# A Mamba, feed-forward and attention kernel on eight cores: how the convolution's taps and the matrices are loaded, and the order of work

## The edit

The four taps of 256 channels come in as one row of 4 KB on partition 0, not as 512 KB on 128 partitions; a new step of PE multiplies it with a column of ones into two PSUM banks, and DVE takes it from there for WC. The queue now issues the row, the own tokens and the matrices of the fronts before the wait for the branch. The other matrices come after the feed-forward weights, and A.out and the group matrix wait for them. The order lists of all engines in both programs are rewritten; the heads of FIRST are shown.

```diff
--- before
+++ after
-MATS = [("ident", P), ("w_z", DI), ("w3", MT * D), ("w_xproj", DT * 104), ("w_out", DT * D), ("w_dt", DI), ("qw", D), ("kw", D), ("vw", D),
+MATS = [("ident", P), ("w_z", DI), ("w_xproj", DT * 104), ("w_dt", DI), ("w_out", DT * D), ("w3", MT * D), ("qw", D), ("kw", D), ("vw", D),
         ("ow", D), ("group", P)]
+FRONT_MATS = MAT_AT["w_dt"][1]
...
-COMMON = {"pe": "", "act": "", "dve": "C.cent C.pick", "pool": "C.mean C.eps C.one"}
+COMMON = {"pe": "", "act": "", "dve": "C.cent", "pool": "C.mean C.eps C.one"}
 FIRST = {
     "pe": """
-S.cent S.var C.warm4 S.px0 S.px1 C.warm2 M.cent S.pz1 S.pz0 C.warm6 S.xp C.warm1 S.dt0 S.dt1 C.warm4 M.var S.C M.px1 M.px0 M.pz1
-M.pz0 M.xp S.B M.dt0 M.dt1 N.px0 N.px1 N.pz1 N.pz0 N.xp A.B0 A.C0 S.sum A.B1 A.C1 N.dt1 N.dt0 A.B2 A.C2 S.out A.B3 A.C3 S.fm0
+S.cent C.taps S.var M.cent S.px1 S.px0 S.pz1 S.pz0 S.xp M.var S.dt1 S.dt0 S.B M.px1 M.px0 M.pz1 M.pz0 C.warm4 C.warm2 C.warm6
+M.xp M.dt0 C.warm1 M.dt1 C.warm4 S.C N.px1 N.px0 N.pz1 N.xp A.B0 A.C0 S.sum A.B1 A.C1 A.B2 N.pz0 N.dt1 A.C2 N.dt0 A.B3 A.C3
...
     "act": """
-S.sq S.ln C.aexp S.rs S.sx1 S.sx0 S.sz0 M.sq S.sz1 S.ab1 S.ab0 S.se M.ln M.rs S.sl C.rest0 M.sx1 C.rest1 M.sx0 M.sz1 C.rest2
-M.sz0 S.exps M.re0 M.ab0 M.ab1 C.rest3 M.re1 M.se M.sl N.sx1 N.sx0 N.sz1 N.sz0 A.dec0 A.cc0 A.dec2 A.dec1 A.cc1 N.re1 A.dec3
+S.sq C.aexp S.ln S.rs S.sx1 S.sx0 S.sz1 M.sq S.sz0 M.ln S.ab0 M.rs S.ab1 S.se S.sl M.sx1 C.rest0 M.sx0 M.sz1 M.sz0 S.exps
+C.rest1 C.rest3 M.re0 M.ab0 M.ab1 M.re1 M.se M.sl N.sx1 C.rest2 N.sx0 N.sz1 A.dec0 A.dec1 A.cc0 A.dec2 A.cc1 N.sz0 A.dec3 A.cc2
...
     "dve": """
-C.conv S.norm C.wh0 C.aneg S.bhi S.bdr S.blo C.wh1 C.wh2 M.norm S.re1 S.re0 S.dl S.dx S.sd1 S.sd0 C.wh3 M.bhi M.bdr M.blo S.su0
-S.su1 S.ss0 S.ss1 C.some M.dl S.sg1 S.sg0 M.dx N.bhi A.u0 N.blo A.scan0 N.bdr A.u1 A.keep0 S.y1 A.scan1 S.y0 A.u2 A.keep1 S.yz
+C.pick
+C.conv S.norm C.wh0 C.aneg S.bhi S.blo S.bdr C.wh1 S.re0 M.norm S.re1 S.dl C.wh2 S.sd1 S.sd0 C.wh3 S.dx S.su0 M.bdr M.bhi M.blo
+S.su1 S.ss0 S.ss1 M.dl S.sg1 S.sg0 M.dx N.bhi A.u0 N.bdr A.scan0 C.some A.keep0 A.u1 N.blo A.scan1 A.keep1 A.u2 S.y1 A.scan2
...
         WL = sb("WL", [P, NFMAT], f32r)
         C = sb("C", [P, NCOL])
         WC = sb("WC", [P, DC, DI])
+        taps_row = WC[0:1, :, :].rearrange("p k n -> p (k n)")
         w_in = sb("w_in", [P, DI])
         mean_w, cent_w, cgroup_w = sb("mean_w", [P, P]), sb("cent_w", [P, P]), sb("cgroup_w", [P, P])
         eps_col, one_col = sb("eps_col", [P, 1]), sb("one_col", [P, 1])
...
         ident_in, taps_in, wx_in, cols_in = sem("ident_in"), sem("taps_in"), sem("wx_in"), sem("cols_in")
-        mats_in, rep_in, role_in = sem("mats_in"), sem("rep_in"), sem("role_in")
+        mats_in, rest_in, rep_in, role_in = sem("mats_in"), sem("rest_in"), sem("rep_in"), sem("role_in")
         w_in_parts = [sem(f"w_part{k}_in") for k in range(WPARTS)]
         extra_in, own_in = sem("extra_in"), sem("own_in")
         stored, spec_stored = sem("stored"), sem("spec_stored")
...
         def _(sp):
             sp.dma_start(role_sb[:, :], role).then_inc(role_in, 16)
             sp.dma_start(M[:, 0:P], mats[:, 0:P]).then_inc(ident_in, 16)
+            sp.dma_start(taps_row, taps).then_inc(taps_in, 16)
             sp.dma_start(x_extra[:, :], extra).then_inc(extra_in, 16)
             sp.dma_start(C[:, :], cols).then_inc(cols_in, 16)
             sp.dma_start(w_in[:, :], w_x).then_inc(wx_in, 16)
+            sp.dma_start(x_own[:, :], own).then_inc(own_in, 16)
+            sp.dma_start(M[:, P:FRONT_MATS], mats[:, P:FRONT_MATS]).then_inc(mats_in, 16)
             sp.wait_ge(arrived, 4)
-            sp.dma_start(WC[:, :, :].rearrange("p k n -> p (k n)"), taps).then_inc(taps_in, 16)
-            sp.dma_start(x_own[:, :], own).then_inc(own_in, 16)
-            sp.dma_start(M[:, P:], mats[:, P:]).then_inc(mats_in, 16)
             for k in range(WPARTS):
                 sp.dma_start(staged[:, k * WPART:(k + 1) * WPART], fmats[:, k * WPART:(k + 1) * WPART]).then_inc(w_in_parts[k], 16)
+            sp.dma_start(M[:, FRONT_MATS:], mats[:, FRONT_MATS:]).then_inc(rest_in, 16)
             sp.dma_start(t_rep[0:NT, :], rep).then_inc(rep_in, 16)
             for k, h in enumerate(("A", "B")):
                 sp.wait_ge(*ROLES[0].V.after(h + ".fres1"))
...
                 def cgroup(_, k):
                     pool.wait_ge(ident_in, 16)
-                    pool.wait_ge(mats_in, 16)
+                    pool.wait_ge(rest_in, 16)
                     ended(pool.tensor_tensor(cgroup_w[:, :], mat("ident"), mat("group"), ALU.subtract), "T")
                 def kblk_(_, k):
...
                 def conv(_, k):
-                    dve.wait_ge(taps_in, 16)
+                    dve.wait_ge(*E.after("C.taps"))
                     dve.wait_ge(wx_in, 16)
-                    ended(dve.tensor_tensor(WC[:, :, :], WC[:, :, :], w_in[:, :].unsqueeze(1).broadcast_to([P, DC, DI]), ALU.mult), "C")
+                    wide = PS[:, 1:3, :].rearrange("p a (k n) -> p (a k) n", n=DI)
+                    ended(dve.tensor_tensor(WC[:, :, :], wide, w_in[:, :].unsqueeze(1).broadcast_to([P, DC, DI]), ALU.mult), "C")
                 def wh(_, k):
                     dve.wait_ge(w_in_parts[k], 16)
...
                     F = FRONT[f]
                     te.wait_ge(*S.after(f"{f}.sq"))
                     ended(mm(bank(F.banks[1], 0, F.wide), mean_w[:, :], F.mr[:, :]), f)
+
+                def taps_(_, k):
+
+                    te.wait_ge(taps_in, 16)
+                    te.wait_ge(*G.after("C.one"))
+                    for half in range(2):
+                        last = mm(bank(1 + half), one_col[0:1, 0:1].broadcast_to([1, P]), taps_row[0:1, half * H:(half + 1) * H])
+                    ended(last, "C")
                 def px(f, d):
                     F = FRONT[f]
...
                 def out(h, _):
                     te.wait_ge(*made(f"{h}.yz"))
+                    te.wait_ge(rest_in, 16)
                     if h == "A":
                         te.wait_ge(*V.after("C.known"))
                     for d in range(DT):
...
                         te.wait_ge(*V.after("T.sel"))
                         ended(mm(p_q[:, 0:NT], mat("ow"), att[0]), "T")
-                    return {"cent": cent, "var": var, "px": px, "pz": pz, "xp": xp, "dt": dt, "B": B_, "C": C_, "sum": sum_, "out": out, "warm": warm,
+                    return {"cent": cent, "taps": taps_, "var": var, "px": px, "pz": pz, "xp": xp, "dt": dt, "B": B_, "C": C_, "sum": sum_, "out": out, "warm": warm,
                             "count": count, "fm": fm, "fv": fv, "gp": gp, "vp": vp, "h": h_, "hh": hh, "dn": dn, "co": co, "vo": vo,
                             "ci": ci, "vi": vi, "q": q_, "k": k_, "v": v_, "kk": kk, "vv": vv, "ck": ck, "vk": vk, "vit": vit,
                             "rep": rep_, "qq": qq, "cq": cq, "vq": vq, "logit": logit, "pt": pt, "att": att_, "diff": diff, "ow": ow}
...
                            + [rows(f(f"L0_ffn_{n}_w").T, MT) for n in ("h1", "h2")], axis=1)
     m("w3", rows(f("L0_ffn_w3_w").T, MT))
-    taps = np.broadcast_to(f("L0_attn_a_conv_w").reshape(DI, DC).T.reshape(1, DC * DI), (P, DC * DI))
+    taps = f("L0_attn_a_conv_w").reshape(DI, DC).T.reshape(1, DC * DI)
     for name in ("qw", "kw", "vw", "ow"):
         m(name, f("L0_attn_b_" + name).T)
     part = np.arange(P)
```

More of the change, by code:

```diff
@@ L61 @@
[L61 to L68, removed]
@@ L69 @@
-A.hh6 T.h3 A.hh7 T.h2 A.dn1 T.hh0 T.hh2 T.hh3 T.dn0
+S.cent C.taps S.var M.cent S.px1 S.px0 S.pz1 S.pz0 S.xp M.var S.dt1 S.dt0 S.B M.px1 M.px0 M.pz1 M.pz0 C.warm4 C.warm2 C.warm6
+M.xp M.dt0 C.warm1 M.dt1 C.warm4 S.C N.px1 N.px0 N.pz1 N.xp A.B0 A.C0 S.sum A.B1 A.C1 A.B2 N.pz0 N.dt1 A.C2 N.dt0 A.B3 A.C3
+S.out A.B4 C.count S.fm0 A.C4 A.sum0 S.fv0 A.B5 A.C5 A.B6 A.sum1 A.C6 S.vp1 A.sum2 S.gp1 A.B7 S.vp0 A.C7 S.gp0 B.B0 A.sum3 B.C0
+A.sum4 S.gp3 S.vp3 S.gp2 B.B1 S.vp2 A.sum5 A.sum6 B.C1 A.sum7 C.warm107 B.C2 C.warm104 B.B2 A.out S.h0 A.fm0 C.warm102 B.B3 S.h3
@@ new lines @@
+B.sum0 B.C3 S.h2 A.fv0 B.B4 B.sum1 B.C4 B.B5 S.hh0 B.C5 S.hh2 S.hh3 B.C6 B.B6 B.sum2 A.gp0 A.vp1 B.B7 A.gp1 A.vp0 S.dn0 B.sum3
+B.C7 B.sum4 T.co T.vo A.gp2 B.sum5 A.vp2 T.ci A.vp3 A.gp3 T.vi B.sum6 B.sum7 A.h0 T.k T.v T.q B.out A.h3 B.fm0 T.kk T.vv A.h2
+T.ck T.vk B.fv0 A.hh0 T.vit T.qq0 T.rep T.cq0 A.hh3 A.hh2 B.gp1 T.vq0 B.vp0 B.vp1 B.gp0 A.dn0 A.fm1 B.vp2 B.gp3 B.gp2 T.logit0
+B.vp3 A.fv1 B.h0 B.h2 T.pt0 B.h3 T.att0 A.gp4 A.gp5 A.vp4 A.vp5 T.qq1 T.cq1 T.vq1 B.hh0 B.hh3 B.hh2 T.logit1 B.dn0 A.vp7 B.fm1
@@ L70 @@
+A.gp7 A.gp6 T.pt1 B.fv1 T.att1 A.vp6 B.vp5 B.gp5 T.qq2 B.vp4 B.gp4 T.cq2 T.vq2 B.vp7 B.vp6 B.gp6 B.gp7 T.logit2 A.h4 B.h4 B.h6
+T.pt2 B.h7 T.diff T.att2 A.h7 T.ow A.h6 T.fm0 B.hh4 T.fv0 B.hh6 B.hh7 T.vp1 T.gp1 T.vp0 T.gp0 T.gp3 T.vp3 T.gp2 T.vp2 A.hh4 T.h0
+A.hh6 A.hh7 T.h2 T.h3 A.dn1 T.hh0 B.dn1 T.hh2 T.hh3 T.dn0
 """,
     "act": """
-S.sq S.ln C.aexp S.rs S.sx1 S.sx0 S.sz0 M.sq S.sz1 S.ab1 S.ab0 S.se M.ln M.rs S.sl C.rest0 M.sx1 C.rest1 M.sx0 M.sz1 C.rest2
```

(38 more changed lines are left out.)

41 lines of the change are left out of this document (22 added, 19 removed).

## The program it belongs to

```python
x = x + mamba(_layernorm(x), ...)
x = x + _L0_ffn_ref(_layernorm(x), ...)
x = x + _L0_attn_b_ref(_layernorm(x), ...)
x = x + _L0_ffn_ref(_layernorm(x), ...)

def mamba(x, W_in, conv_w, conv_b, W_xproj, W_dt, b_dt, A_log, D_param, W_out):
    x_b, z = jnp.split(x @ W_in, 2, axis=-1)                   # 256 and 256 wide
    xpad = jnp.pad(x_b, ((0, 0), (D_CONV - 1, 0), (0, 0)))     # D_CONV = 4
    xc = conv_b
    for k in range(D_CONV):
        xc = xc + xpad[:, k:k + Tlen, :] * conv_w[:, k]
    xc = _silu(xc)
    proj = xc @ W_xproj                                        # 8 + 16 + 16
    delta = softplus(proj[..., :8] @ W_dt + b_dt)
    # h = exp(delta * A) * h + delta * B * xc;  y = C . h + D_param * xc, token by token
    return (y * _silu(z)) @ W_out
```

## The kernel as it stood

| | value |
|---|---|
| time, median of 3 | 226.77 us (226.43 to 229.61) |
| the profiled execution's own time | 226.77 us |
| its span (slowest core) | 225.0 us |
| spans of the even cores 0, 2, 4, 6 | 224.9, 219.3, 221.6, 225.0 us |
| spans of the odd cores 1, 3, 5, 7 | 209.6, 208.1, 206.0, 211.4 us |
| busy on core 6: PE, DVE, ACT, POOL | 191.7, 142.8, 148.4, 69.1 us |
| DVE busy from 50 to 70 us, core 6 | 19.70 us |
| share of PE in the chain that ended last | 37% |

### One profiled run, no edit

One profiled execution on the slowest core, in us unless ns is written; L12 is line 12 of the kernel. 1 busy time (PEld: TensorE's weight loads), 2 busy tenths in 40 slices (PEclk: granted clock), 3 DMA queues, 4 the chain that ended last, 5 costly groups with the idle time before them and its releaser, 6 DMA issues. The chain is left out here.

```text
span 225.0 us, 3179 instructions; the slowest of 8 cores (206.0 to 225.0 us)
## 1 busy us (share of the span) xinstructions
PE 191.7 (85%) x1047; PEld 158.2 (70%) x1047; DVE 142.8 (63%) x322; ACT 148.4 (66%) x298; POOL 69.1 (31%) x50
## 2 busy tenths in 40 slices
...
DMA packets 2119, 5.73 MB, mean 25 GB/s; under 512 B 370, under 2 KB 1010, under 8 KB 1970
## 3 DMA queue, kind: packets, MB, share of 16 engines
...
## 5 line engine op out<-in xcount | busy, mean ns | idle before, releaser
L508 POOL TENSOR_TENSOR U<-U,cs 128x1024 f32<-128x1024 f32 x16 | 38.2, 2388 | 38.0 <-DVE carried L938 24.6
L584 ACT ACT_TABLE_LOAD x36 | 46.2, 1283 | 0.6
L1216 PE MATMUL PS<-U,M 128*128 128x512 f32 x48 | 29.1, 736 | 0.9 <-DVE front L968 0.9
L1216 PE MATMUL PS<-front_rounded,pick 96*128 96x256 f32 x64 | 21.1, 426 | 9.2 <-ACT cs L689 5.0
L1216 PE MATMUL PS<-one_role_rounded,WH 128*128 128x64 f32 x160 | 25.9, 316 | 3.0 <-DVE one_role_rounded L1017 2.1
L679 ACT ACTIVATE A<-front,a_neg 128x256 f32<-128x256 f32 x64 | 27.0, 497 | 2.0 <-DVE U L933 2.0
L1216 PEld LDWEIGHTS PS<-one_role_rounded,WH 128*128 128x128 f32 x160 | 24.7, 235 | 5.0 <-DVE one_role_rounded L1017 2.2
L1216 PE MATMUL PS<-fb,WH 128*128 128x256 f32 x160 | 25.0, 310 | 1.0 <-DVE fb L1017 0.8
L1216 PE MATMUL PS<-fa,WH 128*128 128x256 f32 x160 | 25.3, 304 | 0.1
L1216 PEld LDWEIGHTS PS<-front_rounded,pick 96*128 96x128 f32 x64 | 13.7, 252 | 16.1 <-issue 15.6
L1216 PEld LDWEIGHTS PS<-fb,WH 128*128 128x128 f32 x160 | 22.2, 211 | 2.4 <-DVE fb L1017 1.2
...
## 6 DMA issues: line engine op xcount, KB each, us to landing
...
```

The lines of the kernel that those rows point to most:

```text
L508: ended(pool.tensor_tensor(u, u, c, ALU.mult), h)
L584: act.preload_act_table_set({"ln": "natural_log_exp_and_others", "silu": "silu_and_others", "gelu": "gelu_and_others"}[name])
L1216: return te.matmul(out, w, x, start=start, stop=stop, **kw)
```

## Forecast, written ahead of the run

Even cores bound the kernel, by PE's chain of waits from about 116 us and DVE's scans ahead of it. Taps 1 + order 2.5 = 3.5 us at the scans, 3.3 at the end: 226.8 - 3.3 = 223.5 us, range 219.8 to 227.2.

## On the chip

Faster: a run takes 4.6% less time than it did.

The kernel with the change takes 216.9 us (median of 12 runs, 214.47 to 228.81) against 227.75 us before (12 runs, 221.96 to 229.87). The ratio is 0.954, 95% interval 0.949 to 0.959: 4.6% faster. In three of the twelve runs after (223.9 to 228.8 us) one even core and the odd core beside it had a lower granted clock than the others all through, a slow state that the ratio leaves out. The profiled execution took 215.22 us.

What follows compares the result with a forecast made beforehand.

Steps and rivals of the forecast that it cites:

- Only the even cores count: Whole kernel: even cores end last (224.9 and 225.0 us), odd ones by 211.4, so only the even cores' program sets the time.
- The taps, loaded as one row and spread by PE: Head: PE spreads the row in 2.0 to 3.7 us, the norm ends at 10.0 to 11.9; gain 0 to 1.8 us, say 1.
- The head's order: Head: centring runs under the product on WC, fillers leave the path; 2.5 us on the speculative front, up to 5 at own.
- These 3.5 us: Head to scans on DVE: 1 from the taps plus 2.5 from the order, of which 3.3 us reach the end.
- The fillers of the head: Head: fillers of 1.17 and 1.55 us leave the path, counted within the order's 2.5 us gain.
- The rewritten late order: Late steps on a full PE: fillers moved and halves interleaved otherwise, costing 2 us in the slower case.
- the sentence on the other side: Spread holds the variance until 10.4 us, head gains nothing, late order costs 2 us: 228.8 us; slower by over 2%: 0.07.

## Looking back

### Why the prediction was wrong

The prediction was 223.5 us, range 219.8 to 227.2; the kernel takes 216.9, outside it. The direction was right, the place and the size were not.

The main cause: the rewritten order of the even cores' steps behind 81 us. With only that part of the change the kernel takes 216.0 us, against 229.0 for the kernel before beside it (fastest run 221.0) and 216.9 with the whole change. With only the new loading it takes 225.6.

The order acts in two ways on the scans of the core's second half (B.scan0 to B.scan7), where DVE leads. It keeps PE's clock at 2.4 GHz from 89 us up to 104 us or later. With the old order the clock fell at 94 to 99 us for 14 to 17 us on most even cores, and these scans took 43.7 to 44.5 us there, with 5.3 to 6.9 us of waits of DVE in them, mostly for PE; on the others it fell at 100 to 102 us for 7 us, and they took 38.2, with 1.3 us of waits. Eight of twelve even cores in three profiles with the old order were of the slow kind, none of twelve with the new one, which takes 36.7 to 37.0. And since the slowest core sets the time, one such core is enough. The two kinds of core are also in the profile of the kernel with the new order behind 129 us only (43.9 and 44.0, 38.2 and 38.2), so they are not a matter of one execution. The other way is that DVE's operations with two SBUF inputs no longer run into a product of POOL. That removes 4.3 us on a core of the 38.2 kind, of which 2.9 come back as waits of DVE (idle 4.2 us in this stretch against 1.3): the net is the 1.4 us between 38.2 and 36.8.

Point by point:

- Only the even cores count: right. They are the slowest before and after (213.4 us against 202.8 for the slowest odd one).
- The taps, loaded as one row and spread by PE, give about 1 us at the product on WC (0 to 1.8): right on the mean, 0.9 us, but from a gain of 2.8 us to a loss of 0.9 on single cores, and of no use at the end. That product ended at 8.5 to 12.4 us after, 11.3 to 11.8 before.
- The head's order gives 2.5 us on the speculative front and up to 5 us at the own one: right. The first rows of the speculative front were ready at 16.3 us on core 2 and 18.8 on core 6 instead of 20.2 to 20.5, and the own norm ended at 20.7 to 23.2 us instead of 25.6 to 26.0.
- These 3.5 us reach the scans and then, as 3.3, the end: the first step that failed. The first scans ended at 50.1 to 51.5 us, before the change at 48.9 to 50.6, so nothing arrived there. The fillers of the head (1.17 and 1.55 us) were counted as cost alone and the clock as given. The clock fell at 8 to 9 us in both kernels, but was back at 18 or 19 us before and only at 26 or 29 us after (cores 2 and 0). So the own projection took 5.25 us on core 2 instead of 3.69, and the 16 speculative products ahead of it 3.62 instead of 2.27. Also 12 filler products (2.84 us) had moved behind that projection, and DVE waited 5.96 us for the product behind them on that core. I had looked at what left the path, not at what stood in its place. That the low clock and these moves took the head's gain back is read from the traces; no run tried the head alone, and why the clock stayed low there, with PE busy 13.00 of 13 us from 12 to 25 us, is open.
- The rewritten late order was a risk of 2 us in the sentence on the other side, and a gain in no term: the second step that failed, and the one that put the time outside the range. It was the whole gain. The sign that I passed over was in the profile of before: even cores with the same program at 219.3 and 225.0 us. The faster one had its full clock from 80 to 101 us; the trace showed what a better order could give every core.

What these scans do not explain is 4.0 us between the last of them and the last product, on core 6. With the new order in that part alone it takes 87.1 to 87.4 us, against 90 on three even cores of before and 87.0 on the fourth. The rest came with the new order ahead of it, on cores whose clock fell less: with the whole change there was no low clock up to the last product on the two cores with 82.7 us, and some 10 us of it on the two with 86. Which steps do it was not tried. This part also matters against the best runs of before: of the 5.0 us between 221.0 and 216.0 the scans give 1.4 (38.2 to 36.8), and most of the rest lies behind them.

That the clock hangs on what PE did before is shown by the fillers: with the new order behind 81 us but without 6 products that nobody reads the kernel takes 222.3 us, with them 216.0. These scans took 5.0 to 5.4 us longer without them: 1.5 to 1.7 us are a new collision of DVE with POOL, the rest is nearly all DVE waiting while the clock is low. The Trainium skill, page "TensorE: Matmul & The Clock Gate", section "HAM oscillation — how this bites in real kernels", tells of a kernel in which PE waits between bursts of products and its clock falls in each of these waits. The windows here agree that the clock falls where PE waits, from 1.00 to 0.50 behind a stretch where PE was busy 1.82 of 4 us; the longest single wait in it was 1.83 us. The stall of DVE is told on the page "SBUF — State Buffer", section "Who interferes with whom": a DVE instruction with two SBUF inputs contends with a GpSimd instruction that reads SBUF, and the one issued second blocks. The trace agrees: 2.82 us when issued 0.10 us behind POOL's product of 2.37 us, 0.70 us when issued ahead of it.
